# A gated attention and mixture-of-experts kernel: bulk loads gated on attention tiles, and split queries and keys stored once in HBM

**Trace summary.** The page is one execution under the profiler, slowest core; times in us unless marked ns, Lnnn a source line. Parts: engine busy times, 40 slices in busy tenths (PEclk is TensorE's granted clock), DMA queues, the critical chain, the costliest instruction groups (busy, mean ns, idle before and its releaser), DMA issues. The chain is left out here.

```text
span 237.7 us, 7497 instructions; the slowest of 8 cores (230.0 to 237.7 us)
## 1 busy us (share of the span) xinstructions
PE 218.8 (92%) x2828; PEld 176.6 (74%) x2828; DVE 159.5 (67%) x412; ACT 134.1 (56%) x300; POOL 60.7 (26%) x107
## 2 busy tenths in 40 slices
PE   6999499899999999999899997999999889989996
PEld 5787397797888857666587764776877677779995
DVE  4875536678979799799924496999549144256472
ACT  3499733444868652853888474969853606243300
POOL 5610225883602452520711840000000020000000
PEclk9999769999999999999999999999999999999999
DMA  5797911472769758777169358500160000000000
GB/s 88 173 199 118 391 47 30 107 169 65 182 160 275 166 168 183 146 232 211 34 187 239 93 176 209 172 3 0 30 243 3 0 3 0 3 0 3 0 0 15
DMA packets 24979, 26.86 MB, mean 113 GB/s; under 512 B 13248, under 2 KB 19136, under 8 KB 24320
## 3 DMA queue, kind: packets, MB, share of 16 engines
q1 hardware_dynamic: 24832, 26.25, 43.3%
q10 hardware_dynamic: 112, 0.13, 0.2%
HBM read 20.02 MB, written 6.36 MB: 111 GB/s over the span
## 5 line engine op out<-in xcount | busy, mean ns | idle before, releaser
L1283 ACT ACTIVATE pt<-bank 128x512 f32<-128x512 f32 x112 | 57.9, 617 | 6.0 <-PE bank L1016 5.8
L1508 DVE TENSOR_REDUCE nm<-bank 128x1 f32<-128x512 f32 x88 | 55.5, 682 | 2.5 <-PE bank L990 2.3
L1016 PE MATMUL bank<-qaf,kaf 112*128 112x128 bf16 x480 | 33.5, 219 | 1.0 <-issue 0.3
L1016 PEld LDWEIGHTS bank<-qaf,kaf 112*128 112x128 bf16 x480 | 28.6, 97 | 6.3 <-issue 2.8
L1034 PE MATMUL bank<-pt,vf 128*32 128x128 f32 x896 | 30.5, 276 | 0.3 <-ACT pt L1283 0.3
L990 PE MATMUL bank<-kaf,qaf 96*128 96x512 bf16 x88 | 24.8, 380 | 1.9 <-issue 1.4
L1034 PEld LDWEIGHTS bank<-pt,vf 128*32 128x32 f32 x896 | 22.7, 109 | 4.3 <-issue 1.2
L1675 POOL TENSOR_TENSOR rstd<-ve,neghalf 128x1 f32<-128x1 f32 x11 | 6.1, 552 | 67.8 <-DVE ve L1337 54.8
L890 PE MATMUL bank<-q_consts 128*128 128x128 f32 x136 | 21.8, 288 | 0.4 <-DMA q_consts<-in_q_consts 0.4
L1511 DVE TENSOR_REDUCE ft<-bank 128x4 f32<-128x512 f32 x32 | 20.2, 683 | 2.3 <-PE bank L996 2.2
L1536 DVE RECIPROCAL rec<-bank 128x8 f32<-128x8 f32 (+1 forms) x20 | 4.4, 220 | 24.2 <-PE bank L1041 23.7
(11 more groups left out here) (192 smaller groups left out, 409.4 us busy)
## 6 DMA issues: line engine op xcount, KB each, us to landing
kaf<-k_parts SPq DMA_DIRECT2D x5, 768.0 KB, 6.1
edge<-in_f_edges SPq DMA_DIRECT2D x6, 384.0 KB, 14.7
wg<-in_moe_gate SPq DMA_DIRECT2D x8, 256.0 KB, 5.1
wu<-in_moe_up SPq DMA_DIRECT2D x8, 256.0 KB, 5.7
edge<-in_moe_down SPq DMA_DIRECT2D x8, 256.0 KB, 4.6
qaf<-q_parts SPq DMA_DIRECT2D x10, 192.0 KB, 4.3
k_parts<-kp SPq DMA_DIRECT2D x5, 384.0 KB, 3.1
k_parts<-kp SPq DMA_DIRECT2D x5, 256.0 KB, 3.7
```

Source lines behind the costliest of these rows:

```text
L1016: last = pe.matmul(bank[:, P * r:P * r + P], kk[0:KROWS, h, P * kt:P * kt + P], q[0:KROWS, h, :], start=True, stop=True)
L1283: act.activation(pt(s_)[:, :, :], bank[:, :].rearrange("p (a t) -> p a t", a=4), ACT.Exp, scale=float(DH[kind]) ** -0.5).then_inc(sems['ex ...
L1508: dve.tensor_reduce(m[:, h:h + 1], bank[:], AX.X, ALU.max, negate=True).then_inc(sems[read(s_)], 1)
```

**Starting point.**

- time, median of 3: 238.2 us
- profiled execution: 239.43 us; span of its slowest core (core 0) 237.7 us
- TensorE busy, core 0: 218.8 us, 92% (fillers included: L890 21.8 us)
- VectorE, ScalarE, GpSimd: 159.5, 134.1, 60.7 us
- DMA, core 0: 26.86 MB, of it 6.36 MB written to HBM; 13248 of 24979 packets under 512 B
- granted clock, core 0, 26 to 32 us: 0.59, TensorE busy 3.97 of 6 us
- spans of cores 0 to 7: 237.7, 230.0, 231.7, 234.9, 230.0, 232.5, 236.9, 231.9 us

**Task.**

```python
# x (2, 512, 128), ctx_768 (2, 77, 96)
x = x + tanh(g_xattn[0]) * xattn0(layernorm(x), ctx_768)   # 16 heads of 8
x = x + tanh(g_ffn[0])   * nodes(layernorm(x))             # below
x = x + tanh(g_xattn[1]) * xattn1(x_normed, ctx_768)
x = x + tanh(g_ffn[1])   * moe(x_normed)                   # 64 experts, top 8, hidden 64

def nodes(inputs):                                         # 6 nodes, 8 heads of 16, S = 512
    nodes = {-1: inputs}
    for c in range(6):
        q = ew[c, 0] * (nodes[c - 1]   @ We[eq] + be[eq])
        k = ew[c, 1] * (nodes[snode]   @ We[ek] + be[ek])
        v = ew[c, 2] * (nodes[in_v]    @ We[ev] + be[ev])
        nodes[c] = act_w[c] * mha(q, k, v, Wq[c], Wk[c], Wv[c], Wo[c]) + q
    return layernorm(nodes[5])
```

**Patch.** The order of the nodes' loads is written out: the table for R, and the weights of nodes 2 to 5, move behind node 1's weights, and the weights of nodes 2 to 5 each wait until TensorE has written the last transposed scores of one X tile. Each mixture-of-experts piece waits for a transposed-score step of its attention unit (its first or its second head group). Of queries and keys three parts are written to HBM instead of six; the repetition that the six products need is made by the reads, three DMAs instead of one, for queries with a broadcast source.

```diff
@@ -56,6 +56,10 @@
 ALONE = (0, 5)
 TOGETHER = [c for c in range(NN) if c not in ALONE]
 EDGES_USED = [('prep', c) for c in range(NN)] + [('prepb', c) for c in ALONE] + [('prepB',)] * bool(TOGETHER)
+
+
+PACE = {2: 0, 3: 2, 4: 1, 5: 3}
+LOADS = [('load_f', 0), ('load_sel', 'Q'), ('load_f', 1), ('load_sel', 'K'), ('load_f', 2), ('load_f', 3), ('load_sel', 'R'), ('load_f', 4), ('load_f', 5)]
 
 
 def biases(c):
@@ -604,8 +608,7 @@
                     ready[u, 0] = max([LOADED.get(u, 0.0)] + [ends[b, last[b]] + HOP for b in need[u]])
     assert all((s_, last[s_]) in ends for s_ in work), 'a step never comes'
     warm = {s_: min(WARM_MOST, int((gap - WARM_LEAVE) / (WARM_EACH if starts[s_, 0] > WARM_FROM else FIRST_EACH))) for s_, gap in idle.items() if gap > WARM_GAP and starts[s_, 0] > FIRST_GAP and s_[0] in MISC + SCORES + ('st',)}
-    loads = [s_ for s_ in order['SP'] if s_[0] in ('load_f', 'load_sel')]
-    order['SP'] = loads + [s_ for s_ in order['SP'] if s_ not in loads]
+    order['SP'] = LOADS + [s_ for s_ in order['SP'] if s_ not in LOADS]
     return {e: [('init',)] + order[e] + [('moe',)] for e in ('PE', 'ACT', 'DVE', 'Pool', 'SP')}, warm, in_bank, sequence
 
 
@@ -722,9 +725,9 @@
         if k == 'otc':
             own['DVE' if s_ in BY_DVE else 'ACT'] = [(copied(s_[1:])[0], 1)]
         if k in ('qw', 'qr'):
-            own['SP'] = [('q_out%d' % q_slot(*s_[2:4]), 48) if k == 'qw' else ('q_in%d' % q_slot(*s_[2:4]), 16)]
+            own['SP'] = [('q_out%d' % q_slot(*s_[2:4]), 32) if k == 'qw' else ('q_in%d' % q_slot(*s_[2:4]), 48)]
         if k in ('kw', 'kr'):
-            own['SP'] = [(k_out(s_[1:]), 48) if k == 'kw' else (k_in(s_[1:]), 16)]
+            own['SP'] = [(k_out(s_[1:]), 32) if k == 'kw' else (k_in(s_[1:]), 48)]
         if k == 's' and s_[1] == 'X':
             own['ACT'] = [('x_exp', 1)]
             own['DVE'] = [('x_max', 1)] if s_[2:] in X_BY_ACT else []
@@ -846,8 +849,8 @@
                  'log_done', 'sig_done', 'gu_written', 'silu_done', 'h_done', 'w_ready', 'wt_written', 'wt_copied', 'wb_written', 'ht_done',
                  'y_done', 'y_added', 'out_done'] + list(total)
         sems = {n: ctx.enter_context(nc.semaphore(n)) for n in dict.fromkeys(names)}
-        qd = [nc.dram_tensor(f"q_parts{n}", (6, P, P), bf16, kind="Internal").ap() for n in range(NQF)]
-        kd = nc.dram_tensor("k_parts", (6, P, SQ), bf16, kind="Internal").ap()
+        qd = [nc.dram_tensor(f"q_parts{n}", (3, P, P), bf16, kind="Internal").ap() for n in range(NQF)]
+        kd = nc.dram_tensor("k_parts", (3, P, SQ), bf16, kind="Internal").ap()
         block = ctx.enter_context(nc.Block())
 
         def node(n, t):
@@ -1715,6 +1718,8 @@
                     sp.dma_start(QC[:, 2 * P + 8:], q_consts[:, 2 * P + 8:]).then_inc(sems['load_q1'], 16)
                 elif k == 'load_f':
                     c = s_[1]
+                    if c in PACE:
+                        W('st_written', last_st('X', 0, PACE[c]))
                     sp.dma_start(EDGE[:, c, :, :], f_edges[:, c, :, :]).then_inc(sems['f_in%d' % c], 16)
                     sp.dma_start(NODEW[:, c, :, :], f_nodes[:, c, :, :]).then_inc(sems['f_in%d' % c], 16)
                 elif k == 'load_sel':
@@ -1731,6 +1736,8 @@
                     sp.dma_start(SELE, c_sel_e).then_inc(sems['load_sel_e'], 16)
                 elif k == 'load_moe':
                     a, j = divmod(s_[1], 8)
+                    paced = ('st', 'F') + UNITS[s_[1] // 2] + (s_[1] % 2, 0)
+                    W('st_written', paced)
                     first = s_ == next(o for o in order['SP'] if o[0] == 'load_moe' and o[1] // 8 == a)
                     if a == 2 and first:
                         for o in EDGES_USED:
@@ -1752,10 +1759,9 @@
                     if b and b not in FAST:
                         W(*q_in(*b))
                     W('q_hi_Pool', made)
-                    sp.dma_start(to[0:3].rearrange("b p t -> p b t"), QP[n][:, 0:1, :].broadcast_to([P, 3, P])).then_inc(sem_, 16)
+                    sp.dma_start(to[0], QP[n][:, 0, :]).then_inc(sem_, 16)
                     W('q_split_Pool', made)
-                    sp.dma_start(to[3:5].rearrange("b p t -> p b t"), QP[n][:, 1:2, :].broadcast_to([P, 2, P])).then_inc(sem_, 16)
-                    sp.dma_start(to[5], QP[n][:, 2, :]).then_inc(sem_, 16)
+                    sp.dma_start(to[1:3].rearrange("b p t -> p b t"), QP[n][:, 1:3, :]).then_inc(sem_, 16)
                 elif k == 'qr':
                     _, kind, c, t = s_
                     slot = q_slot(c, t)
@@ -1763,7 +1769,10 @@
                     b = q_before(c, t)
                     if b:
                         W('st_written', last_st(kind, *b))
-                    sp.dma_start(qa(c, t)[0:96, :, :].rearrange("p h t -> p (h t)"), qd[slot].rearrange("b (d h) t -> (b d) (h t)", d=16)).then_inc(sems['q_in%d' % slot], 16)
+                    for part in range(3):
+                        lo, n = 16 * QPART.index(part), QPART.count(part)
+                        rows = qd[slot][part].rearrange("(d h) t -> d (h t)", d=16).unsqueeze(0).broadcast_to([n, 16, 8 * P])
+                        sp.dma_start(qa(c, t)[lo:lo + 16 * n, :, :].rearrange("p h t -> p (h t)"), rows).then_inc(sems['q_in%d' % slot], 16)
                 elif k == 'kw':
                     _, kind, c, t = s_
                     made, sem_ = ('ks',) + s_[1:], sems[k_out(s_[1:])]
@@ -1773,17 +1782,18 @@
                         if splitter(('kb',) + o) == 'Pool':
                             W(k_in(o), ('kr',) + o)
                     W('k_hi_Pool', made)
-                    sp.dma_start(kd[5, :, lo:lo + w], KP[:, 0, lo:lo + w]).then_inc(sem_, 16)
+                    sp.dma_start(kd[0, :, lo:lo + w], KP[:, 0, lo:lo + w]).then_inc(sem_, 16)
                     W('k_split_Pool', made)
-                    sp.dma_start(kd[0:3, :, lo:lo + w].rearrange("b p t -> p b t"), KP[:, :, lo:lo + w]).then_inc(sem_, 16)
-                    sp.dma_start(kd[3:5, :, lo:lo + w].rearrange("b p t -> p b t"), KP[:, 0:2, lo:lo + w]).then_inc(sem_, 16)
+                    sp.dma_start(kd[1:3, :, lo:lo + w].rearrange("b p t -> p b t"), KP[:, 1:3, lo:lo + w]).then_inc(sem_, 16)
                 elif k == 'kr':
                     _, kind, c, t = s_
                     lo, w = k_cols(t)
                     W(k_out(s_[1:]), ('kw',) + s_[1:])
                     if c >= NK:
                         W('st_written', last_st('F', *last_unit(c - NK, 'st')))
-                    sp.dma_start(ka(c)[0:96, :, lo:lo + w], kd.rearrange("b (d h) t -> (b d) h t", d=16)[:, :, lo:lo + w]).then_inc(sems[k_in(s_[1:])], 16)
+                    rows = kd.rearrange("b (d h) t -> (b d) h t", d=16)
+                    for first, n in ((0, 3), (3, 2), (5, 1)):
+                        sp.dma_start(ka(c)[16 * first:16 * first + 16 * n, :, lo:lo + w], rows[0:16 * n, :, lo:lo + w]).then_inc(sems[k_in(s_[1:])], 16)
                 elif k == 'moe':
                     sp.wait_ge(sems['y_added'], 1)
                     sp.dma_start(out, X[:, 0, :]).then_inc(sems['out_done'], 16)
```

**Estimate beforehand.** The prediction took the kernel to be bound by what feeds TensorE early on and by the slowest core. 238.2 less about 5.5 on the worst core gave 232.7 us, range 229.5 to 237.5; core 3's wait might keep it near 236.

**Effect.** Run time went up by 6.5%.

The changed kernel takes 253.72 us (median of four, 251.86 to 256.43) against 238.21 us, 1.065 times as long (95% interval 1.059 to 1.071). The forecast was 232.7 us.

The account below looks back on a forecast made before the run.

Parts of the forecast that it names:

- reading in three pieces adds two [issues], though each is smaller: Query and key path through HBM: three reads add two issues, each smaller than one that takes 4.3 us to land.
- about even, perhaps 0.5 us better: Whole query path through HBM, fewer writes against more reads: about even, perhaps 0.5 us better; core 3 gains 0 to 3.
- The sign: Writes of query and key parts to HBM: three parts instead of six saves one issue, about 0.4 us.
- The gain that was expected from the reordered loads: Early bulk load behind one 576 KB table instead of three: lands before 25 us everywhere, slow cores gain 5 us.
- with the end moving by as much, since all that follows hangs on it: From the early edge product to the kernel's end: the 5 us gained by the slow cores shortens the end equally.
- this wait on one core with early loads: Core 3, early loads in time: TensorE idles 2.62 us for a query tile through HBM; may keep it near 236.
- The rival that was named: SyncE's held queue delays copies TensorE needs soon: two or three waits like 2.62 us, with clock loss; 243 us, chance 0.08.
- most held copies had slack, as forecast: Query and key copies behind mixture-of-experts loads in the in-order queue: held 1 to 3 us, mostly inside their slack.
- The chance of 0.08 for slower: Whole kernel slower by over 2%: 0.08, against 0.58 for faster by over 2% and 0.34 for within 2%.

**Why the prediction was wrong.**

**The main cause.** The kernel became 6.5% slower because the new query reads from HBM have an access pattern whose outermost dimension counts 3 or 2. With only the copies changed the kernel took 1.063 times the time of before, with no load reordered or paced. With the same copies and the repetition moved inside the 16 rows (same bytes, same number of DMAs, same repeated source, the rows landing in other partitions) it took 1.014; with consecutive rows instead of repeated ones, which leaves wrong parts in some rows, 1.012. Putting an outermost dimension of 3 and 2 on reads that repeat nothing, by gaps between the stored parts, raised 1.026 to about 1.10. So it is the shape and not the repetition. In the traces a query tile reads back in 5.8 to 7.5 us, from its first issue to its last landing, with 3 and 2 outermost (medians of each core, four kernels), and in 3.4 to 5.1 us without, in the kernel before too. In the changed kernel's profile this is a TensorE wait of 5.33 us on the slowest core near 56 us, 6.8 us with the granted clock at the 1.2 GHz level, of which 4.5 us after the wait, and waits of 1.3 to 2.7 us at other tiles. Each of these waits ends 0.09 us after a query tile has landed.

The Trainium skill, "DMA: Bandwidth & Descriptors", section "Rules for kernel authors", states that an outermost dimension of c < 16, "e.g. a leading zero-stride broadcast of c copies", confines the whole DMA to at most c of the 16 DMA engines. The runs agree with what this would bring, in both directions (1.063 to 1.014, 1.026 to about 1.10). So does the number of updates that a query tile's semaphore gets from DMAs: 48 for three reads, 16 each, with 16 or more rows outermost, and 23 in every kernel with 3 and 2 outermost. The traces do not name the engines, so that the missing updates are engines that took no part is an inference from these counts.

**The step that failed: "reading in three pieces adds two [issues], though each is smaller" and the path "about even, perhaps 0.5 us better".** This term was counted by bytes and issues alone, from one read of 192 KB that lands in 4.3 us. Measured, the changed copies alone cost 6.3%, about 15 us. Three things were in it:
- More issues in an in-order queue. Three reads for one, of consecutive rows, cost 2.6% with six parts still written. A tile's read is held by the reads of the tiles ahead of it: on core 1 the reads of the same two tiles, two in the kernel before and six in the changed one, were all out at 46.41 and at 50.02 us.
- Less to write. With three parts stored once and reads of consecutive rows it is 1.2% in place of 2.6%, so three parts in place of six, with one write issue less per tile, are worth about 1.4 points there; with the repeated source it is 6.3% in place of 9.9%, 3.6 points. The sign was forecast rightly. Why the two differ was not looked into.
- The shape of the query reads, which was not priced at all: 5.1 points against consecutive rows (1.063 less 1.012), 4.9 against the repetition inside (1.063 less 1.014), about 12 us.

**The gain that was expected from the reordered loads did not come.** The forecast took 5 us off the slowest core, as its first product of edge weights and projection waited until 29.57 us for a late load. That much of the mechanism was right: with the new order alone that product starts by 25.7 us on every core, and its six matmuls take 0.83 us in place of 1.62. The step that failed is "with the end moving by as much, since all that follows hangs on it". With the new order alone the kernel took 1.0045 times as long (0.9999 to 1.0091), no gain. In its profile the late core fell from 237.7 to 230.6 us, but five cores that had taken 230.0 to 232.5 took 233.2 to 234.1. Seven of eight cores waited 1.89 to 2.50 us near 51 us for a query tile that comes through HBM, and on six of them the granted clock fell after it (0.83 from 50 to 60 us). In the kernel before, three of the four cores whose product started by 25.8 us waited over 1 us at this tile, 1.11, 1.53 and 2.62 us, and only one of the four late ones did, 2.15 us; core 0, the latest, did not. The forecast had seen this wait on one core with early loads, 2.62 us, and left it out for the cores that it made early. Why it also grew on cores that had been in time (1.11 to 1.89, 1.53 to 2.50 us) is open.

**The rival that was named.** It said that the mixture-of-experts loads, waiting in the same queue, would delay copies that TensorE needs soon, for 243 us. The holding is real: with these waits alone SyncE stands at them for 36.6 us on one core, and for up to 7.2 us at a time, where the forecast said 1 to 3. It costs 0.9% (0.6 to 1.3%): most held copies had slack, as forecast, for only one TensorE wait for queries or keys after 60 us reached 1 us. The chance of 0.08 for slower was too low, and the mechanism that came was another one.

**The sum.** Alone, the changed copies, the waits of the mixture-of-experts loads and the new order of the nodes' loads cost 6.3, 0.9 and 0.45%, together about 7.6%; 6.5% (5.9 to 7.1%) were measured with all three. The difference is hardly clear of the intervals and was not looked into. Not tried: a kernel that moves the repetition inside the rows and still computes the right scores, which needs the keys' rows in the same order.

**What to carry to other kernels.**

Before a DMA is made smaller by repeating its source, look at the outermost dimension of its access pattern: a count of 2 or 3 there cost 12 us of 238 here, and the same repetition behind a dimension of 16 cost almost nothing (1.014 against 1.012 with no repetition). Where TensorE is fed through an in-order queue, price a read by the issues ahead of it and by the idle time plus the time at the lower clock that follows. And a gain at one wait must be followed to the next transfer that the engine will meet too early: here, with the new order alone, no gain was left.

**What the runs showed of the hardware.**

- A long wait costs more than itself. On core 1 of the changed kernel TensorE was idle from 50.02 to 55.15 us; the granted clock went to the 1.2 GHz level at 53.90 and back to full at 60.73. Over the whole span TensorE's busy time grew from 216.2 to 222.8 us for the same matmuls, beside 9.8 us more of idle time.
- A query tile's three reads gave its semaphore 48 updates with consecutive rows or the repetition inside and 23 with 3 and 2 outermost, and took 3.8 to 5.1 against 5.8 to 7.5 us from the first issue to the last landing (medians of each core).
- Query reads of the same bytes took 420 ns to issue with consecutive rows, 564 ns with the repetition inside, and 626 to 630 ns where the first two of each three had 3 and 2 outermost (medians of 30 on core 1).
